# Window attention with its heads in partition quadrants and its probabilities turned by VectorE in 32x32 blocks

**Trace summary.** How to read it: one execution, slowest core, us unless ns; L and a number is a source line. 1 busy time by engine, 2 the same in 40 slices (tenths; PEclk the granted TensorE clock), 3 DMA queues, 4 the chain that set the end, 5 groups by cost and what they waited for, 6 DMA issues and landing times.

```text
span 540.7 us, 31828 instructions; the slowest of 8 cores (527.5 to 540.7 us)
## 1 busy us (share of the span) xinstructions
PE 462.0 (85%) x14074; PEld 351.3 (65%) x14074; DVE 396.7 (73%) x777; ACT 414.8 (77%) x859; POOL 384.6 (71%) x402
## 2 busy tenths in 40 slices
PE   0008789999989999999999899999999899899885
PEld 0003457777777676777777777776777677777774
DVE  2873697867867877886977877787796687786761
ACT  0106879879878888898988899898788788788653
POOL 0003188968968869778878779878778778877891
PEclk9999999999999999999999999999999999999988
DMA  8991551552544353353454355346335535325410
GB/s 228 331 313 56 162 134 50 147 162 67 134 119 124 119 150 105 107 164 89 128 145 109 104 150 145 108 110 171 85 105 141 124 96 153 89 77 150 130 23 32
DMA packets 44169, 69.42 MB, mean 128 GB/s; under 512 B 6016, under 2 KB 39808, under 8 KB 44032
## 3 DMA queue, kind: packets, MB, share of 16 engines
q1 hardware_dynamic: 42336, 66.08, 43.4%
q10 hardware_dynamic: 1696, 1.31, 0.9%
HBM read 24.90 MB, written 4.72 MB: 55 GB/s over the span
## 4 chain that ended last, share of the span: by engine, by line
PE 79%; issue 6%; DMA 5%; POOL 4%; DVE 2%; ACT 2%; SPq 0%; ACTq 0%; DVEq 0%; POOLq 0%
PE ring L769 18%; PE ring L837 14%; PE ring L818 13%; PE ring L804 13%; PE ring L854 12%; PE ring L758 10%; DMA k_sb<-x_ch 5%; POOL e_in L354 2%; POOL probs L373 2%; DVE stats L596 1%; ACT q_sb L477 1%; POOL e_half L364 0%; POOL xv L382 0%; DVE w_qkv L592 0%; ACT k_sb L489 0%
## 5 line engine op out<-in xcount | busy, mean ns | idle before, releaser
L354 POOL TENSOR_TENSOR e_in<-s_pos,row_max 128x512 f32<-128x512 f32 x144 | 148.2, 1043 | 45.3 <-DVE row_max L668 42.1
L373 POOL TENSOR_TENSOR probs<-e_sb,row_inv 128x512 f32<-128x512 f32 x144 | 147.4, 1044 | 0.8 <-PE ring L818 0.8
L769 PE MATMUL ring<-xqk,w_qkv 64*64 64x384 f16 x2304 | 120.5, 327 | 8.9 <-issue 7.6
L544 ACT ACTIVATE o_sb<-ring 128x512 f32<-128x512 f32 x144 | 79.1, 609 | 37.8 <-PE ring L837 36.6
L659 DVE TENSOR_TENSOR s_pos<-ring,pos_up 128x512 f32<-128x512 f32 x144 | 92.5, 683 | 16.0 <-PE ring L804 15.2
L501 ACT ACTIVATE v_tok<-ring 128x512 f32<-128x512 f32 x144 | 79.0, 610 | 30.8 <-PE ring L758 22.7
L521 ACT ACTIVATE e_sb<-e_in 128x512 f32<-128x512 f32 x144 | 92.4, 666 | 8.1 <-POOL e_in L354 8.1
L837 PEld LDWEIGHTS ring<-pt_sb,v_sb 64*64 64x64 f32 x4608 | 77.8, 136 | 31.1 <-issue 29.7
L837 PE MATMUL ring<-pt_sb,v_sb 64*64 64x64 f32 x4608 | 87.8, 222 | 10.2 <-issue 8.7
L668 DVE TENSOR_REDUCE row_max<-s_pos 128x8 f32<-128x512 f32 x144 | 93.2, 676 | 0.0
L644 DVE COPY k_sb<-ring 128x384 f32<-128x384 f32 x144 | 71.2, 550 | 28.7 <-PE ring L769 28.6
(11 more groups left out here) (41 smaller groups left out, 324.9 us busy)
## 6 DMA issues: line engine op xcount, KB each, us to landing
v_sb<-v_tok SPq DMA_DIRECT2D x192, 192.0 KB, 3.4
k_sb<-x_ch SPq DMA_DIRECT2D x18, 512.0 KB, 8.5
xv_in<-x_steps SPq DMA_DIRECT2D x24, 192.0 KB, 3.5
xqk_in<-x_pairs SPq DMA_DIRECT2D x12, 384.0 KB, 5.5
res<-x_out SPq DMA_DIRECT2D x24, 192.0 KB, 3.6
out<-y_sb SPq DMA_DIRECT2D x24, 192.0 KB, 3.8
k_sb<-wkv ACTq DMA_DIRECT2D x2, 256.0 KB, 10.2
k_sb<-wq ACTq DMA_DIRECT2D x2, 128.0 KB, 7.8
```

What stands on the lines that cost most here:

```text
L354: pool.tensor_tensor(e_in[:, w], s_pos[:, w], row_max[:, w, :, None].broadcast_to([P, HEADS, L]), ALU.subtract).then_inc(sub_made, 1)
L373: pool.tensor_tensor(probs[:, par, :, w, :], e_sb[:, par, w], row_inv[:, par, w, :, None].broadcast_to([P, HEADS, L]), ALU.mult).then_inc( ...
L769: last = mm(banks_of(use)[st][w * DH:(w + 1) * DH, 0:PAIR_TOK], w_qkv[r, w_part, col:col + DH], xqk[r, pair % 2, x_part, w * PAIR_TOK:(w + ...
```

**Old kernel.**

- time, median of 2 runs: 540.17 us (536.86 to 543.48)
- profiled execution: 542.49 us, span of its slowest core 540.7 us
- other cores' spans: 527.5 to 540.1 us
- busy PE, PEld: 462.0 us (85%), 351.3 us (65%)
- busy DVE, ACT, POOL: 396.7 us (73%), 414.8 us (77%), 384.6 us (71%)
- chain that ended last: PE 79%, issue 6%, DMA 5%, POOL 4%, DVE 2%, ACT 2%
- first and last start of the position add (L659), core 6: 62.5 us and 519.6 us, over 72 slots
- 80 to 500 us, busy PE, DVE, ACT, POOL, PEld: 398.98, 324.75, 359.83, 339.12, 305.78 of 420 us

**Reference program.**

```python
def _L0_conv_ref(x, Wq, Wkv, Wo, bo, pos_emb):      # windows 8x8, 8 heads of 64, x is 4x192x192x64 f32
    x = jnp.roll(x, shift=(-4, -4), axis=(1, 2))
    x_inp = x.reshape(nw, L, c)                     # L = 64 tokens of a window, c = 64
    q = x_inp @ Wq
    k, v = jnp.split(x_inp @ Wkv, 2, axis=-1)
    q = q.reshape(nw, HEADS, L, DH) * SCALE         # a plain reshape: 8 tokens of the window are one "head"
    k = k.reshape(nw, HEADS, L, DH)
    v = v.reshape(nw, HEADS, L, DH)
    sim = jnp.einsum('bhid,bhjd->bhij', q, k) + pos_emb
    out = jnp.einsum('bhij,bhjd->bhid', jax.nn.softmax(sim, axis=-1), v)
    out = out.reshape(nw, L, HEADS * DH) @ Wo + bo
    ...                                             # rolled back

x = x + _L0_conv_ref(_gn(x), ...)                   # _gn: group norm, 32 groups, over the whole image
```

**Modification.** The scores of a slot now lie with (quadrant of two heads, 32 tokens) on the partitions and (w, st, head of the quadrant, half of the tokens, token) along the row. A slot's add, maximum, subtraction, exponential, half sums, sum and multiplication are one instruction of 1024 elements a partition each, not two of 512; the half sums, before taken for one window of two, are taken for both. VectorE transposes the probabilities in 32x32 blocks, SBUF to SBUF; the transposes of TensorE and their copies by ScalarE are gone. Scores and weighted sums are 64 products of a slot each, not 32. ScalarE reads all k (VectorE before) and reads two banks with one instruction. The order of all lists is new.

```diff
             def scores(slot):
-                for h in range(HEADS):
-                    for w, st in CORNERS:
-                        r = slice(w * DH, (w + 1) * DH)
-                        last = mm(banks_of(use)[w][st * L:(st + 1) * L, h * L:(h + 1) * L],
-                                  q_sb[r, pair % 2, st, tile, h, :], k_sb[r, pair % 2, st, tile, h, :],
-                                  start=True, stop=True)
+                for held in range(HELD):
+                    st, even, a = held // (2 * EVEN), held // 2 % EVEN, held % 2
+                    for quad in range(QUADS):
+                        h = quad * EVEN + even
+                        for w in range(WIN):
+                            r = slice(w * DH, (w + 1) * DH)
+                            last = mm(banks_of(use)[quad * ROWS:(quad + 1) * ROWS, w, held * L:(held + 1) * L],
+                                      q_sb[r, pair % 2, st, tile, h, a * ROWS:(a + 1) * ROWS],
+                                      k_sb[r, pair % 2, st, tile, h, :], start=True, stop=True)
...
-            def transposes(slot):
...
-                        last = nc.tensor.transpose(banks_of(use)[half][:, h * P:(h + 1) * P],
-                                                   probs[:, slot % 2, half * HALF + h].rearrange("p w j -> p (w j)"),
-                                                   ident[:, :])
...
             def weigh(slot):
...
-                for h in range(HEADS):
...
-                    for w, st in CORNERS:
-                        r = slice(w * L, (w + 1) * L)
-                        last = mm(banks_of(use)[w][st * DH:(st + 1) * DH, h * L:(h + 1) * L],
-                                  v_sb[r, step % 2, h, tile, st, :], pt_sb[r, h, st * L:(st + 1) * L],
-                                  start=True, stop=True)
+                for w in range(WIN):
+                    for even in range(EVEN):
+                        for b in range(2):
+                            last = [None, None]
+                            for quad in range(QUADS):
+                                r = slice(quad * ROWS, (quad + 1) * ROWS)
+                                for st in range(SETS):
+                                    own = banks_of(uses[quad // 2])[st * DH:(st + 1) * DH, quad % 2, 0:WIN * EVEN * L]
+                                    last[quad // 2] = mm(
+                                        own.rearrange("p (s w e t) -> p w e s t", w=WIN, e=EVEN, t=UNIT_TOK)[:, w, even],
+                                        v_sb[r, step % 2, w, even, b, tile, st, :], pt_sb[r, w, st, even, :, b, :],
+                                        start=b == 0, stop=b == 1)
...
 # VectorE
+            def turn_probabilities(slot):
+                wait(dve, norm_made, slot + 1)
+                if slot >= 1:
+                    wait_filled(dve, ("o", slot - 1, 1))
+                nc.vector.transpose(pt_sb[:, :, :, :, :, :, :].rearrange("p w c e a b n -> p (w c e a b n)"),
+                                    probs[:, slot % 2].rearrange("p x n -> p (x n)")).then_inc(pt_made, 1)
...
-            for step in range(STEPS + 1):
+            for step in range(STEPS + 2):
                 slot = TILES * step
+                turn_probabilities(slot - 3)
+                normalise_for_v(step + 3)
+                sums(slot - 2)
...
+                inverses(slot - 2)
+                finish(step - 2)
+                add_positions(slot)
+                maxima(slot)
+                sums(slot - 1)
+                turn_probabilities(slot - 2)
                 inverses(slot - 1)
...
 # GpSimd
             for step in range(STEPS + 1):
                 slot = TILES * step
...
+                below_max(slot)
                 if step % 2 == 1:
                     low_for_qk(step // 2 + 2)
+                low_for_v(step + 2)
+                probabilities(slot - 1)
+                half_sums(slot)
+                below_max(slot + 1)
+                probabilities(slot)
+                half_sums(slot + 1)
+                below_max(slot + 2)
+                probabilities(slot + 1)
+                half_sums(slot + 2)
 # ScalarE
-                exps(slot - 1, 0)
-                read_pt(slot - 3, 0)
-                read_pt(slot - 3, 1)
...
+                exps(slot - 1)
+                read_k(part("k", step, 1))
+                read_q(part("q", step, 0))
+                read_k(part("k", step, 0))
+                read_v(part("v", step, 1))
+                read_o(slot - 3)
...
 # TensorE
+                output(step - 2)
                 scores(slot)
+                project(part("k", step, 1))
+                project(part("q", step, 0))
+                project(part("k", step, 0))
+                project(part("v", step, 1))
+                weigh(slot - 3)
...
```

More of the change, by code:

```diff
@@ L49 @@
 UNIT_TOK = L // SLICES
-HALF = HEADS // 2
+QUADS = 4
+EVEN = HEADS // QUADS
+ROWS = L // 2
+ROW_SL = SLICES // 2
+ROW_TOK = UNIT_TOK // 2
+HELD = SETS * EVEN * 2
+RES = 3
 SET_TOK = TILES * L
@@ new lines, in part, with scores, weighted @@
+    def part(kind, step, n):
+        use = made_ahead(kind, step, n, steps)
+        if use is not None:
+            uses.append(use)
+    def scores(slot):
+        if 0 <= slot < TILES * steps:
+            uses.append(("s", slot))
+    def weighted(slot):
+        if 0 <= slot < TILES * steps:
+            uses.append(("o", slot, 0))
+            uses.append(("o", slot, 1))
+    for step in range(steps + 2):
+        slot = TILES * step
+        if 2 <= step:
+            uses.append(("out", step - 2))
+        scores(slot)
+        part("k", step, 1)
+        part("q", step, 0)
+        part("k", step, 0)
+        part("v", step, 1)
+        weighted(slot - 3)
+        scores(slot + 1)
+        part("v", step, 0)
+        weighted(slot - 2)
+        part("q", step, 1)
+        part("k", step, 2)
+        part("v", step, 2)
+        scores(slot + 2)
+        weighted(slot - 1)
+        part("q", step, 2)
+        part("q", step, 3)
+        part("k", step, 3)
@@ L120, in build @@
+    return {use: number for number, use in enumerate(uses)}
 def build(nc, x_ch, x_pairs, x_steps, x_out, wq, wkv, wo, bo, pos, out):
@@ L176, in build @@
         w_f = stage_flat[:, STAGES * CHUNK:STAGES * CHUNK + 3 * INNER]
[L178 to L195, removed]
+        early = q_sb[:, :, :, :, :, :].rearrange("p a b c h n -> p (a b c h n)")
+        ident = early[:, 0:P]
+        avg = early[:, P:2 * P]
+        in_group = early[:, 2 * P:2 * P + GROUPS]
+        stats = early[:, 3 * P:3 * P + STATS * 6].rearrange("p (n e) -> p n e", e=6)
+        s_pos = sb("s_pos", [P, WIN * HELD, L])
+        e_in = sb("e_in", [P, WIN * HELD, L])
+        pos_raw = e_in
+        e_sb = sb("e_sb", [P, 2, WIN * HELD, L])
+        e_half = sb("e_half", [P, WIN * HELD, L // 2])
+        probs = sb("probs", [P, 2, WIN * HELD, L])
+        row_max = sb("row_max", [P, WIN * HELD])
+        row_sum = sb("row_sum", [P, WIN * HELD])
+        row_inv = sb("row_inv", [P, 2, WIN * HELD])
+        pt_sb = sb("pt_sb", [P, WIN, SETS, EVEN, 2, 2, ROWS])
+        o_sb = sb("o_sb", [P, SLICES, TILES, QUADS, WIN, EVEN, UNIT_TOK])
+        y_sb = sb("y_sb", [P, RES, SETS, SET_TOK])
+        ring = [pb(f"ring{i}", [P, 2, 512]) for i in range(PAIRS)]
         w_loaded = sem("w_loaded")
@@ L219, in build @@
         w_made = sem("w_made")
-        res_loaded = [sem(f"res_loaded{i}") for i in range(RESBUF)]
+        res_loaded = [sem(f"res_loaded{i}") for i in range(RES)]
         ring_filled = sem("ring_filled")
@@ L230, in build @@
         norm_made = sem("norm_made")
-        y_stored = [sem(f"y_stored{i}") for i in range(2)]
+        pt_made = sem("pt_made")
+        y_stored = [sem(f"y_stored{i}") for i in range(RES)]
         def wait(eng, semaphore, value):
@@ L258, in wait_turned, with part, head_rows, tokens_of @@
                 wait(eng, turned, 16 * len(range(i, SLICES * steps, V_FLYING)))
-        def of_pair(slot, half):
-            return 2 * slot + half + 1
         def is_slot(slot):
             return 0 <= slot < SLOTS
[L266 to L274, removed]
+        def part(kind, step, n):
+            return made_ahead(kind, step, n, STEPS)
+        def head_rows(tensor, pair, s):
+            return tensor[:, pair % 2].rearrange("p b a h (s t) -> p s b (a h) t", t=UNIT_TOK)[:, s]
+        def tokens_of(banks):
+            return banks[:, :, 0:PAIR_TOK].rearrange("p b (u t) -> p b u t", t=UNIT_TOK)
         OUT_LOADS = SETS + WIN
@@ L318, in _ @@
             load_residual(0)
-            load_residual(1)
+            sp.wait_ge(xv_made, 1)
+            load_for_v(VBUF)
+            sp.wait_ge(xqk_made, 1)
+            load_for_qk(QKBUF)
             turn_v(0)
[L322 to L327, removed]
+            for step in range(STEPS + 2):
+                if step + 1 + VBUF < STEPS:
+                    sp.wait_ge(xv_made, step + 2)
+                    load_for_v(step + 1 + VBUF)
```

(147 more changed lines are left out.)

276 lines of the change are left out of this document (79 added, 197 removed).

**Predicted.** TensorE bounds now at 6.44 us a slot, then GpSimd: 1.97 + 1.97 + 1.35 + 0.6 = 5.9 us, taken as 6.05 with waits. 71 x (6.44 - 6.05) = 28 us less gives 512 us, 80% between 492 and 552 us.

**Outcome.** New time over old: 1.478, so slower.

The changed kernel takes 801.48 us (median of 11 runs, 798.58 to 806.63) beside 543.42 us for the kernel before; the ratio is 1.478 (95% interval 1.473 to 1.484). Ratios and their intervals here compare only the executions in which no group of cores was slowed, so they can differ by a per cent from the quotient of the medians. The profiled execution took 800.06 us, its slowest core 798.3 us, the other cores 787.0 to 796.6 us. The position add, one a slot, starts first at 66.1 us and last at 768.3 us: (768.3 - 66.1)/71 = 9.89 us a slot, where it was 6.44 us. That makes 71 x 3.45 = 245 us of the 258; the rest lies at both ends.

A forecast was written before the change was run, and what follows sets the result against it.

The forecast's parts named there:

- TensorE bounds the kernel now: Kernel before, between 80 and 500 us: TensorE is busy 95% of the time, and a slot costs 6.44 us.
- The change takes the transposes out, 1.02 us a slot: TensorE's list: it loses the transposes, 1.02 us a slot; ScalarE's list loses their copies.
- If products overlap fully both stay near 1.1 us: TensorE's scores and weighted sums: twice the instructions, still near 1.1 us each; TensorE needs about 5.4 to 5.6 us a slot.
- The same number of columns: TensorE's scores and weighted sums: they become twice the instructions at an unchanged number of columns.
- GpSimd at 5.9 us a slot: GpSimd takes over from TensorE: subtraction 1.97, multiplication 1.97, half sums 1.35, low parts 0.6 us, nearly without a gap.
- VectorE's turn at 1.2 to 1.4 us: VectorE's turn, estimated from a 512-element reduction's 676 ns; maximum, sum, turn and inverse must finish inside GpSimd's 5.9 us.
- the forecast of 512 us and 6.05 us a slot: Whole kernel: GpSimd's 5.9 us taken as 6.05 for coarser waits, 28 us less; faster by over 2% with 0.68.
- The way to the other side, products spaced by their number, 620 us: Rival on TensorE: 128 small products take 2.2 us, a slot 7.6 us; slower by over 2% with 0.18.

**Why the prediction was wrong.**

The main cause: TensorE gets its instructions at about 62 a us in this kernel, and the change asks for 946 product instructions and as many weight loads a step (3 slots) where 586 were (an f32 product is two such instructions; all counts here are of them). In 100 to 740 us, 156 packets of about 254 instructions came, 62 a us; 2 x 946 instructions then take 1,892/62 = 30.5 us a step, and 3 slots took 29.7 us. With only the number of products raised in the kernel before (970 a step, same corners and columns) it took 818.3 us; with only that number lowered in the changed kernel (562 a step, same small tiles and columns, scores and sums of 128 columns a product) it took 549.7 us. Both stand against 543.4 us before and 801.5 us after.

Step by step:

- "TensorE bounds the kernel now": true, but only in part by what was meant. The forecast took the columns streamed as the bound. The kernel before fetched a packet of instructions each 4.3 us in its steady part, 59 instructions a us; with its scores and sums merged to 128 columns a product (394 products a step in place of 586, the same columns) it fell from 540.4 to 508.3 us (ratio 0.950, 95% interval 0.935 to 0.965).
- "The change takes the transposes out, 1.02 us a slot": true of the streaming, and worth nothing here. With the change but scores and sums in half as many products (562 a step) the kernel took 544 to 550 us, no less than before: 562 is nearly 586. With 128 columns a product in 64x64 corners, both kernels have few products, and the changed one took 510.2 us (370 a step) beside 508.3 us (394 a step) for the kernel that still transposes on TensorE.
- "If products overlap fully both stay near 1.1 us": the step that failed. Scores and sums took 1.8 and 2.1 us of busy time a slot between 100 and 740 us, and had 1.0 and 1.1 us of gaps before them besides, in place of the 1.1 us each of the forecast. The number of products was seen, and was priced only as a doubt about their spacing; that their instructions have to be fetched got no term. ("The same number of columns" holds for one product; in sum a slot streams 4,096 columns for the scores in place of 2,048, through twice as many tiles; with half as many products, the kernel took 549.7 us so and 544.05 us with 2,048 columns in 64x64 corners.) The "issue" of 6% in the chain, and the idle time with the releaser "issue" before small products, stood in the profile of the kernel before and got no price.
- GpSimd at 5.9 us a slot: right within 5%. It measured 1.90 + 1.90 + 1.27 + (22.0 + 19.7)/72 = 5.7 us, but it never set the pace in the changed kernel. It comes near to it once the products are few: with 370 a step the changed kernel took 510.2 us, 5.93 us a slot, and GpSimd was busy 91% of a stretch of 100 us and held 23% of the chain, TensorE 33%. That this lies beside the forecast of 512 us and 6.05 us a slot is no proof of the forecast: scores and sums are a quarter as many products there, and larger ones.
- VectorE's turn at 1.2 to 1.4 us: it took 1.245 us.
- The way to the other side, products spaced by their number, 620 us: the right kind of rival, at a chance too small and a third of the loss. It used the spacing within a group, 1.09 us for 64 (17 ns each). That part came about: of the 3.45 us more a slot, 1.5 are busy time of scores and sums. The 1.1 us of transposes went away, as it also said. But it had no term for the other parts, 2.1 us of gaps and 0.8 us of longer projections and output. Over a whole step the supply is slower than a group: each product instruction more, with its load, cost 26 to 30 ns.

Not the cause: the small tiles, with half as many products, came out 6 us above 64x64 corners. The new order and the whole-slot waits are all in the changed kernel with 370 products a step (64x64 corners, 128 columns a product), which took 510.2 us.

The granted clock fell to 0.82 to 0.85. Behind a pause of 3.7 us that ended at 394.9 us, for example, it fell to 1.2 GHz at 395.8 us and stayed there to 406.0 us, and 24 projection products took 2.14 us; 24 of them took 1.17 us at 2.4 GHz, at 341.6 us. It stretches the long products by 0.8 us a slot, but the kernel before with its products raised to 970 a step had 0.93 to 0.96 and took longer still. How much a steady full clock would give back to the changed kernel was not tried, but little went to it where cores differed: with 562 products a step in 64x64 corners, cores 0 to 3 had 0.86 to 0.87 and TensorE idled 36 to 38 us between 100 and 480 us, cores 4 to 7 had 0.96 to 0.98 and it idled 56 to 60 us, and the spans (533 to 541 and 527 to 534 us) were only some 7 us apart.

Another rate of supply was not tried either. That the pauses are waits for instruction packets is read from when they end: in the changed kernel 111 of 113 pauses over 0.4 us end 1.2 to 1.7 us after a packet has landed, in the kernel before 20 of 20, and with its products raised to 970 a step 86 of 87. It agrees with six runs in which only the number or the form of the products was changed. Open is what shares supply, clock and waits for other engines have at 562 products a step, where a supply of 62 to 65 instructions a us would have allowed 500 to 530 us and 544 to 550 us were measured.

The Trainium skill, "Runtime: NRT & Kernel Launch", section "Instruction fetch mechanics", describes the same blocks: 16 KiB, 256 instructions, fetched by the sequencer's own DMA queue. The traces agree, with 16 KB packets of about 254 instructions. The page adds that crossing a block is "mostly hidden"; that agrees with the kernel before at 394 products a step, which has no pause over 0.4 us in 360 us on its slowest core. In the changed kernel 152.6 us of idle time in 640 us contradict it, and the measurement decides.

**What to carry to other kernels.**

Merge small products along the streamed side where they share a stationary operand; half as many products for scores and sums, with the same columns, took 5% off the kernel before and 31% off the changed one. (These runs price the merging only: two heads have different stationary operands, and the merged products compute other values.) "Issue" inside a group whose waits are passed is a question for the instruction queue, not noise; whether the pauses end at a fixed time behind its packets tells it from other waits.

**What the runs showed of the hardware.**

- The instruction packets have a period of their own. In the changed kernel, with no data packet in between, it had a median of 3.7 us (83 cases, 68 instructions a us), and with over 400 data packets in between 4.5 us (57 cases, 57 a us). The instructions came more slowly beside data traffic; no run changed the traffic alone.
- A pause ends about 1.4 us after the packet has landed, not at once (median of 113 pauses; 111 of them between 1.2 and 1.7 us).
- The price of a product has a knee. Each product instruction more, with its load, cost 26 to 30 ns from 562 to 970 a step, and about 7 ns from 370 to 562 in the changed kernel ((544.05 - 510.2)/(192 x 24)) and from 394 to 586 in the kernel before ((540.4 - 508.3)/(192 x 24)).
- With f32 products in tiles of 64x32 and 32x64, 128 columns each, the kernel took 549.7 us, and with 64x64 corners of 64 columns and as many products 544.05 us, 1% less.
- VectorE transposes 128x1024 f32 in 32x32 blocks in 1.245 us, as long as its add (1.224 us) and its maximum (1.220 us) over the same elements.
